# Batches written out instead of looped, another order of transfers and of GpSimd's work, and expert numbers loaded tile by tile

## What was changed

The loop over the batches of attention is written out on all engines. On the transfer queue, the peaks of batch b's second half are issued ahead of the rows of batch b + 1's second half. GpSimd splits these peaks ahead of the second layer norm's statistics, and its four scatters move up between other work; two steps of ScalarE move with them. In the experts' tiles, TensorE loads three numbers at the head of each 16, and one more behind the upward products of each tile but the last.

```diff
 def iterations(engine, body):
-    for b in range(-4, 4):
-        body(b, b % 2)
-    with engine.Fori(2, NB // 2 - 2) as i:
-        body(i * 2, 0)
-        body(i * 2 + 1, 1)
-    for b in range(NB - 4, NB + 4):
+    for b in range(-4, NB + 4):
         body(b, b % 2)
...
 # SyncE, the transfer queue
                 def body(b, par):
+                    if live(b):
+                        load_peaks(b, par, 1)
                     if live(b + 1):
                         load_rows(b + 1, 1 - par, 1)
-                    if live(b):
-                        load_peaks(b, par, 1)
...
 # ScalarE
-                        if p == 1 and live(b - 2):
-                            normalise(b - 2, shift2, rs2, nb2, xhat2, ready["norm2"], normed2)
                         if p == 2 and live(b + 2):
                             wait(act, line_rested, b + 2)
                             nc.scalar.activation(line_part[:, 1, :], line_rest[:], ACT.Copy).then_inc(line_mid.sem, 1)
+                        if p == 2 and live(b - 2):
+                            normalise(b - 2, shift2, rs2, nb2, xhat2, ready["norm2"], normed2)
...
-                        if p == 6 and live(b + 3):
+                        if p == 7 and live(b + 3):
                             wait(act, dim_rested, b + 3)
                             nc.scalar.activation(dim_part[:, 1], dim_rest[:], ACT.Copy).then_inc(dim_mid.sem, 1)
...
 # GpSimd
-                        if p == 0 and live(b - 2):
-                            inverse_std(b - 2, var2, mv2, ve2, nm2, norm_step2, rs2, rstd2, nb2, shift2, normed2)
                         if p == 1 and live(b):
                             split_peaks(b, 1)
+                        if p == 1 and live(b - 2):
+                            inverse_std(b - 2, var2, mv2, ve2, nm2, norm_step2, rs2, rstd2, nb2, shift2, normed2)
...
                         if p == 4 and live(b - 3):
                             count_run(b - 3)
                             scatter_ready(b - 3)
+                            scatter(b - 3, 1 - par, 0)
                         if p == 5 and live(b + 1):
                             split_peaks(b + 1, 0)
+                        if p == 5 and live(b - 3):
+                            scatter(b - 3, 1 - par, 1)
...
+                        if p == 6 and live(b - 3):
+                            scatter(b - 3, 1 - par, 2)
                         if p == 6 and live(b + 4):
                             inverse_std(b + 4, var, mv1, ve1, nm1, norm_step, rs1, rstd, nb1, shift, normed)
+                        if p == 6 and live(b - 3):
+                            scatter(b - 3, 1 - par, 3)
...
-                        if p >= 4 and live(b - 3):
-                            scatter(b - 3, 1 - par, p - 4)
...
 # TensorE, experts
-                    expert = known(mybir.EngineType.PE, expert_i, span(tile_at(i, 0), count + 2), E - 1)
+                    expert = list(known(mybir.EngineType.PE, expert_i, span(tile_at(i, 0), 3), E - 1))
                     for r in range(count):
                         upward(i, r, expert[r + 2])
+                        if r < count - 1:
+                            expert += known(mybir.EngineType.PE, expert_i, one(tile_at(i, r + 3)), E - 1)
```

## The computation

```python
h = _layernorm(x) * (1 + ca) + sa
# attention: q, k, v = h @ w_qkv.T + b_qkv, by head
L = p1[..., _PI] * p2[..., _PJ] - p1[..., _PJ] * p2[..., _PI]       # six products per head
lines = L / clip(norm(L), 1e-12)                                    # of written and of read lines
incidence = einsum('bqhp,bkhp->bhqk', read_lines, write_lines @ _J6)
bias = incidence * decays ** (q - k) * (q > k) * bias_scale
logits = where(causal, einsum('bhqd,bhkd->bhqk', q, k) * scale + bias, -inf)
x = x + ga * (softmax(logits) @ v @ w_out.T + b_out)
h = _layernorm(x) * (1 + cb) + sb
# experts: the two best of h @ Wg, weights by softmax of the two
u, v = h @ W1[e], h @ W2[e]
y = (u * sigmoid(u) * v) @ W3[e]
x = x + gb * sum(weight[e] * y for the two experts)
```

## The kernel as it stood

| what | value |
|---|---|
| median of three runs | 1249.24 us |
| profiled execution | 1243.33 us, span 1241.5 us |
| busy, whole span | TensorE 80%, VectorE 73%, GpSimd 68%, ScalarE 58% |
| granted TensorE clock, mean | 0.959 |
| one looped iteration without the turn: rows of the second half issued | 444.57 us |
| the same: peaks of the second half issued | 447.25 us |
| the same: scores that wait for these peaks start, after 0.81 us of waiting | 450.90 us |
| TensorE's wait for peaks in the iterations with the loop's turn | 1.87 to 2.38 us |

### Its profile

How to read it: one execution, slowest core, us unless ns; L and a number is a source line. 1 busy time by engine, 2 the same in 40 slices (tenths; PEclk the granted TensorE clock), 3 DMA queues, 4 the chain that set the end, 5 groups by cost and what they waited for, 6 DMA issues and landing times. The chain is left out here.

```text
span 1241.5 us, 33824 instructions
## 1 busy us (share of the span) xinstructions
PE 994.0 (80%) x9409; PEld 780.5 (63%) x9410; DVE 910.2 (73%) x2382; ACT 726.2 (58%) x1612; POOL 847.0 (68%) x1493
## 2 busy tenths in 40 slices
PE   2348898888888888888888888888884399999967
PEld 2236676666666666666666666666662288788853
DVE  6127898888888888888888888888884455555537
ACT  3336676667666676766667676666554155555530
POOL 7656768888787787888778788878525166656550
PEclk9999999999999999999999999999996599999998
DMA  9056554555555455555555555455610433323239
GB/s 286 29 147 176 152 150 130 153 155 158 139 139 139 133 149 141 159 154 137 140 133 151 142 159 151 136 145 135 187 38 24 131 85 85 84 81 83 79 96 359
DMA packets 205989, 169.09 MB, mean 136 GB/s; under 512 B 56944, under 2 KB 183408, under 8 KB 205808
## 3 DMA queue, kind: packets, MB, share of 16 engines
q1 hardware_dynamic: 194400, 143.21, 42.4%
q0 software_dynamic: 8704, 18.04, 4.8%
q10 hardware_dynamic: 2832, 7.20, 1.5%
HBM read 90.81 MB, written 76.78 MB: 135 GB/s over the span
## 5 line engine op out<-in xcount | busy, mean ns | idle before, releaser
L807 DVE TENSOR_REDUCE peak<-pre 128x6 f32<-128x768 f32 x256 | 243.2, 950 | 80.1 <-PE pre L647 79.8
L1039 ACT ACTIVATE PT<-sc 128x768 f32<-128x768 f32 x256 | 206.6, 807 | 154.0 <-DVE sc L795 152.6
L632 PE MATMUL sc<-queries,KT 128*128 128x256 bf16 x512 | 142.8, 279 | 92.9 <-DMA queries<-peakT 46.0
L795 DVE TENSOR_TENSOR sc<-sc,tt 128x512 f32<-128x512 f32 x256 | 177.2, 692 | 38.5 <-PE sc L634 32.6
L1528 POOL DMA_INDIRECT yab<-y_out,xt x136 | 130.2, 957 | 107.6 <-issue 59.8
L828 DVE TENSOR_TENSOR tt<-inc,decay 128x512 f32<-128x512 f32 x256 | 173.9, 679 | 0.3 <-PE inc L621 0.3
L1210 POOL DMA_INDIRECT xg<-stage,slot_i x128 | 133.8, 1046 | 58.2 <-issue 39.6
L647 PE MATMUL pre<-causal,identb 128*128 128x256 bf16 x512 | 143.0, 279 | 0.0
L646 PE MATMUL pre<-KT,queries 120*128 120x256 bf16 x512 | 141.8, 277 | 0.0
L634 PE MATMUL sc<-identb,causal 128*128 128x256 bf16 x512 | 141.2, 276 | 0.0
L632 PEld LDWEIGHTS sc<-queries,KT 128*128 128x128 bf16 x512 | 50.0, 98 | 141.5 <-ACT PT L1039 71.8
(11 more groups left out here) (263 smaller groups left out, 2815.9 us busy)
## 6 DMA issues: line engine op xcount, KB each, us to landing
KT<-kq_rows SPq DMA_DIRECT2D x64, 480.0 KB
queries<-kq_rows SPq DMA_DIRECT2D x64, 336.0 KB
kq_rows<-dim_part SPq DMA_DIRECT2D x64, 192.0 KB, 2.2
kq_rows<-line_part SPq DMA_DIRECT2D x64, 144.0 KB, 2.0
QI<-kq_rows SPq DMA_DIRECT2D x64, 144.0 KB
xt<-xg SPq DMA_DIRECT2D x136, 65.0 KB, 1.8
kq_rows<-dim_part SPq DMA_DIRECT2D x64, 128.0 KB, 2.2
kq_rows<-line_part SPq DMA_DIRECT2D x64, 96.0 KB, 2.0
```

What stands on the lines that cost most here:

```text
L632: nc.tensor.matmul(sc[:, n, 0:T], KT[par][:, h, 0:P], QF[par][:, h, :], start=True, stop=False)
L795: nc.vector.tensor_tensor(diag, diag, tt[p % 2][:], ALU.add).then_inc(added.sem, 1)
L807: nc.vector.reduce_max(peak[half][:, i:i + 2, 0:3], pre[:, :, 0:3 * P].rearrange("p n (g k) -> p n g k", g=3), AX.X)\
L1039: nc.scalar.activation(PT[p % 4][:], sc[:, :, 0:3 * P], ACT.Exp).then_inc(exped.sem, 1)
```

## Forecast, written ahead of the run

TensorE and VectorE, sharing one score buffer and both busy over 80% of mid-attention, were taken as the bound, so holes in TensorE's order show. 32 + 12 + 7 = 51 us off 1249 gave 1198 us, range 1174 to 1222.

## Measured

Faster: a run takes 2.8% less time than it did.

The changed kernel took 1213.04 us (median of 8 runs, 1209.21 to 1216.1); the kernel before, run beside it, 1248.03 us (8 runs). The ratio is 0.9719 (95% interval 0.9701 to 0.9738): about 35 us faster. The profiled execution took 1214.08 us, its span 1212.3 us, 29.2 us less than the span before.

A forecast was written before the change was run, and what follows sets the result against it.

The forecast's parts named there:

- 32 us for the loop: Middle of the attention part: writing out the 24 looped iterations saves 24 x (27.29 - 25.97) = 32 us.
- 12 us for the peaks ahead of the rows: Attention's transfer queue: of roughly 20 us of peaks wait remaining without the loop, 12 us counted as gain.
- 7 us for the experts' numbers: Expert part, ring starts: three loads instead of 18 recover about 7 of 10.8 us of TensorE idle time.
- the loop's turn as a cost of 1.3 us per iteration: Looped attention iterations: the turn costs about 2.7 us per pair, seen as TensorE's longer wait for the peaks.
- the 25.97 us that the prediction took for a written-out iteration: Middle of attention: a written-out iteration with all stages live takes 25.97 us, against 27.29 on average looped.
- later rows: Second half's rows start almost 3 us later; their 9.1 us wait grows; worst case 2 us in each of 32 iterations.
- 44 us forecast for the attention part: Attention part: the loop's 32 us and the peaks' 12 us, taken together off 1249 us.

## Afterwards

### Why the sum held and its terms did not

The kernel fell from 1248.03 to 1213.04 us (ratio 0.9719, interval 0.9701 to 0.9738). The forecast was 1198 us, 1174 to 1222, from three terms: 32 us for the loop, 12 us for the peaks ahead of the rows, 7 us for the experts' numbers. The total lies in the range, but the gain was put 16 us too large, and that it lies there at all is partly luck: the loop was priced too high and the peaks too low, and the two errors offset each other.

**The main cause is the peaks' place on the transfer queue.** The peaks (row maxima of the pre-scores) are 12 KB that TensorE's scores of the second half of the heads wait for, and they stood behind 960 KB of rows (keys, queries and lines of the next batch) that are wanted only later. The changed kernel with the rows first again took 1259.62 us, 47 us more than with the peaks first; nothing else differed. TensorE then waited 67.8 us for the peaks and 8.8 us for rows in all; with the peaks first 2.9 us for the peaks and 29.7 us for rows. The kernel before with the peaks first as its only change took 1228.51 us (ratio 0.9879, interval 0.9809 to 0.9949), the one of the two steps tried alone that moved the time, and the one without which the rest of the change is a loss.

The Trainium skill, "DMA: Bandwidth & Descriptors", section "Queues, rings and completion order", says that each transfer engine takes the descriptors of a ring in the order of the ring. The traces agree: with the rows issued 2.1 us ahead of the peaks, the scores began 4.86 us after the issue of the peaks, having waited 1.94 us for them; with the peaks ahead of the rows, scores began 2.77 us after the issue of theirs without a wait.

**Part of what the waits cost came behind them, in TensorE's clock.** Before, a wait of 1.87 to 2.38 us for the peaks stood in every second of the formerly looped iterations, and behind eight of these twelve the granted clock was 0.50 for some 3.4 us. In one pair of neighbouring iterations, such a stretch made the way from these scores to the next 1.38 us longer (4.25 us against 2.87 with the clock at 1.00). Changed, one stretch of this kind is left; with the rows first again the granted clock from 207 to 825 us is 0.96, against 1.00. An estimate from these figures: seven stretches less, at 1.38 us each, are about 10 of the 32.4 us that these iterations gained. No run separates the clock from the waits.

**The step that failed: the loop's turn as a cost of 1.3 us per iteration.** The prediction took the 2.7 us by which every second iteration of the loop was longer for the price of the loop's turn, and counted 32 us for all 24. With only the loop written out the kernel took 1249.25 us, ratio 0.9985 (0.9956 to 1.0013): no gain. The iterations no longer alternated regularly (25.59 to 29.38 us), but the mean iteration was no shorter, 27.33 us against 27.13, and the wait for the peaks rose from 46.0 to 54.3 us. So the short iteration of a pair was no sample of a steady state without the turn. Nor was the 25.97 us that the prediction took for a written-out iteration: each iteration was timed from a matmul in its fourth of eight steps, and this stretch, from batch 27 to batch 28, runs mostly through the last looped iteration and is itself the short one of its pair. The turn was also in the wrong stretch: on TensorE it follows each odd batch and so lies in the short one. What made the long one longer is in the trace: of 2.70 us in the same pair of neighbours, 1.24 us are a longer wait for the peaks (2.05 us against 0.81) and 1.38 us the stretch at a clock of 0.50 behind it. Both go with the peaks' place on the queue: with the loop kept and the peaks first, the waits for the peaks fell to 3.2 us and the iterations lay between 25.46 and 27.21 us.

**The turn does cost something once the peaks no longer hide it.** The changed kernel with its loop put back took 1224.66 us (ratio 0.984, interval 0.9786 to 0.9894), about 12 us more by the medians. So the effect of writing out depends on what else waits: nothing before, about 12 us of the 35 after. The terms do not add; as a step on top of the peaks, the 32 us should have been some 12.

**The peaks, counted as 12 us, were priced too low.** Alone they gave about 19 us by the medians (the interval allows 6 to 24 us); on top of the rest, 47 us. The prediction allowed for later rows, and that part was right: the wait for rows rose from 9.1 to 58.0 us with the peaks alone. The new order of GpSimd and ScalarE, to which the prediction gave no price of its own, shortens that wait: with the order of before put back it was 56.5 us, with the new order 29.7. That the rows follow earlier because GpSimd splits the peaks earlier is likely, but not shown. Even so the time differed by only 5.6 us in the medians, with intervals that overlap; whether the new order pays is open. With the rows first, the run with everything but the peaks took about 10 us more than the one with only the loop written out.

**The experts' numbers gave 4 us of the 7.** From the first tile to the last, 214.0 us became 209.9 us. No run changed the loads alone, but the stretch is 213.1 to 214.0 us in the three traces with the old loads and 208.5 to 209.9 us in the five with the new ones. TensorE's idle time of 10.8 us at the head of each 16 tiles is gone from the list of waits; part of it came back as a wait for VectorE's x_lo, 6.0 us instead of 2.1.

**VectorE's added 27 us explain little of the gap between forecast and time.** The changed kernel keeps VectorE busy for 937.3 us instead of 910.2. The cast of the slots took 892 ns on average instead of 171, and the sum of the one-hot rows 483 ns instead of 176; with the order of before put back they took 276 and 218 ns, so it is the new order that lets them meet a longer GpSimd operation. The timelines of VectorE and of GpSimd show the same stretch:

```profile
441.15 1.59 DVE L889 CAST slot_i<-slot_f 128x4 int32<-128x4 f32 x1
```

```profile
441.07 1.65 POOL L1132 TENSOR_TENSOR line_part<-line_rest,line_part 96x768 bf16<-96x768 f32 x1
```

The cast, 512 numbers, ends at 442.74 us, when GpSimd's operation ends at 442.72. The Trainium skill, "SBUF — State Buffer", section "Who interferes with whom", says that VectorE's copies and casts in a two-port mode, and its operations on two SBUF inputs beside a GpSimd instruction that reads SBUF, share a pair of ports with GpSimd, that the one that issues second stands still for the whole of the other's operation, and that reductions never contend on this chip. The trace agrees: written as reductions the two take 156 and 187 ns, and the standstill moves on to the next operation on two SBUF tensors (755 ns instead of 289). The 27 us could have been the missing gain. But the run with the two written as reductions, with VectorE's busy time down to 923.5 us, took 1209.15 us (ratio 0.9678, interval 0.9656 to 0.9701), about 4 us less than the changed kernel, and VectorE's wait for the pre-scores rose from 58.8 to 70.7 us: of the time given back, most turned into waiting. With the order of before put back on GpSimd and ScalarE, VectorE's busy time fell to 913.4 us, all but 3 of the 27, and the time was 1218.59 us, no better; but there the rows were waited for longer, so the price of VectorE's time alone is open.

**The ends of the pipeline lost time, which was not foreseen.** By the matmul that marks each iteration in the two traces, the 24 formerly looped iterations gained 32.4 us (651.0 to 618.6), of 44 us forecast for the attention part. The three intervals before them grew from 74.63 to 77.72 us and the four after them from 85.53 to 88.98, 6.5 us together; from 840 to 915 us TensorE waits for rows there, 1.42 to 2.17 us at a time, 7.5 us in all. Within the looped stretch, by which chain of events the queue sets the length of an iteration was not shown further.

### What to carry to other kernels

On an in-order transfer queue, a small transfer that the bottleneck engine waits for goes ahead of large ones with slack; then look which wait the large ones bring. Do not price a cost from iterations of uneven length: only the mean of a pair is a sample, and what makes one longer may not be what stands nearest to it; look at its waits and at the granted clock behind them. Where several waits hide one another, the parts of a change do not add, and the value of each is what the time loses when it alone is taken out.

### What was not expected of the hardware

A cast of 4 numbers in each of 128 partitions took 1.59 us on VectorE, over nine times its 0.17 us of before, beside a GpSimd operation of 1.65 us; a reduction with the same result took 0.156 us on average, but handed the standstill to the next operation on two SBUF tensors. Behind eight of twelve waits of 1.87 to 2.38 us TensorE ran at a granted clock of 0.50 for some 3.4 us; where it was read, that cost 1.38 us. Written out, the loop moved 70 instruction packets (1.15 MB) instead of 25 on the first of the two instruction queues, at 0.4% of the transfer engines' time, and no wait among the longer ones is put down to it.
